# Five GpSimd steps of a state-space layer, each issued as two or three operations in place of one

**Profiler page.** The page is one execution under the profiler, slowest core; times in us unless marked ns, Lnnn a source line. Parts: engine busy times, 40 slices in busy tenths (PEclk is TensorE's granted clock), DMA queues, the critical chain, the costliest instruction groups (busy, mean ns, idle before and its releaser), DMA issues.

```text
span 4300.5 us, 114704 instructions
## 1 busy us (share of the span) xinstructions
PE 3960.3 (92%) x43854; PEld 3308.8 (77%) x43854; DVE 3925.5 (91%) x7376; ACT 3173.7 (74%) x5123; POOL 3523.1 (82%) x2566
## 2 busy tenths in 40 slices
PE   0289999999999999999999999999999999999996
PEld 0168888888888888888888888888888888888885
DVE  8889999999999999999999999999999999999991
ACT  0067778778777877877777787777778778777874
POOL 0168888888888888888888888888888888888885
PEclk9989999999999999999999999999999999999998
DMA  9301111111111111111111111111111111111101
GB/s 390 135 20 41 44 31 46 38 31 46 38 43 34 46 38 31 46 38 41 36 46 38 31 46 38 36 40 42 42 31 46 38 31 46 39 44 32 46 24 34
DMA packets 114795, 213.24 MB, mean 50 GB/s; under 512 B 19664, under 2 KB 86096, under 8 KB 111184
## 3 DMA queue, kind: packets, MB, share of 16 engines
q1 hardware_dynamic: 114256, 205.90, 15.3%
HBM read 155.50 MB, written 50.33 MB: 48 GB/s over the span
## 4 chain that ended last, share of the span: by engine, by line
PE 57%; POOL 23%; issue 14%; DVE 4%; DMA 1%; ACT 0%; POOLq 0%; SPq 0%; DVEq 0%; ACTq 0%
PE shared L1114 16%; PE shared L1158 14%; PE conv L1114 10%; POOL xt L383 4%; POOL L L424 4%; PE shared L1210 4%; POOL yboth L470 3%; PE ybank L1254 3%; PE ybank L1234 3%; POOL CE L415 3%; POOL Xboth L435 3%; POOL ylo L477 3%; PE shared L1200 2%; POOL R L401 2%; DVE yboth L783 2%
## 5 line engine op out<-in xcount | busy, mean ns | idle before, releaser
L401 POOL TENSOR_TENSOR R<-dAs,cst 128x1024 fp32r<-128x1024 f32 x384 | 782.2, 2037 | 267.9 <-PE shared L1210 228.0
L835 DVE SCALAR_TENSOR_TENSOR acc<-conv,wcv,acc 128x504 f32<-128x504 f32 x1152 | 823.4, 729 | 25.4 <-ACT acc L602 21.7
L839 DVE SCALAR_TENSOR_TENSOR acc<-conv,wcv,acc 128x504 f32<-128x504 f32 x1152 | 824.5, 734 | 11.4
L477 POOL TENSOR_TENSOR ylo<-yboth,yhi 128x768 fp32r<-128x768 f32 x256 | 474.4, 1853 | 160.1 <-ACT yhi L552 160.1
L470 POOL TENSOR_TENSOR yboth<-ya,yboth 128x512 f32<-128x512 f32 x384 | 494.8, 1289 | 52.6 <-ACT ya L543 48.2
L424 POOL TENSOR_TENSOR L<-L,G 128x512 f32<-128x512 f32 x384 | 492.4, 1289 | 16.3 <-ACT L L656 16.3
L1114 PE MATMUL conv<-xhi,win_lo 128*128 128x512 f32 (+1 forms) x1344 | 413.8, 416 | 57.5 <-DVE xlo L992 28.9
L552 ACT ACTIVATE yhi<-yboth 128x768 fp32r<-128x768 f32 x256 | 215.9, 844 | 306.3 <-PE shared L1158 289.1
L962 DVE TENSOR_TENSOR yboth<-ybank,Xboth 64x512 f32<-64x512 f32 (+1 forms) x576 | 396.0, 688 | 49.6 <-PE ybank L1254 37.7
L543 ACT ACTIVATE ya<-shared,bet,gam 128x512 f32<-128x512 f32 x384 | 300.2, 782 | 134.1 <-POOL yboth L470 85.6
L1114 PE MATMUL conv<-xlo,win_hi 128*128 128x512 f32 (+1 forms) x1344 | 389.2, 398 | 0.0
(11 more groups left out here) (131 smaller groups left out, 10241.2 us busy)
## 6 DMA issues: line engine op xcount, KB each, us to landing
xt<-in_x_channels_dram SPq DMA_DIRECT2D x64, 768.0 KB, 4.4
xres<-in_x_dram SPq DMA_DIRECT2D x512, 96.0 KB, 2.6
out_dram<-xres SPq DMA_DIRECT2D x512, 96.0 KB, 3.0
yboth<-in_x_channels_dram SPq DMA_DIRECT2D x8, 2048.0 KB, 9.8
acc<-in_x_channels_dram SPq DMA_DIRECT2D x8, 2048.0 KB, 9.8
Xboth<-in_x_channels_dram SPq DMA_DIRECT2D x8, 2048.0 KB, 9.8
yboth<-in_L_conv_W_in_dram SPq DMA_DIRECT2D x2, 790.0 KB, 9.0
Xboth<-in_W_out_dram SPq DMA_DIRECT2D x1, 1152.0 KB, 8.7
```

What stands on the lines that cost most here:

```text
L401: pool.tensor_tensor(R[:, :, :, :].rearrange("p s h l -> p (s h) l"), a, tri.unsqueeze(1).to_broadcast([128, 16, W]), ALU.mult).then_inc(s ...
L477: pool.tensor_tensor(ylo[:, p % 2], yz[:, :, 128 * p:128 * p + 128], yhi[:, p % 2].bitcast(F32), ALU.subtract).then_inc(sem["ylo"], 1)
L835: return dve.scalar_tensor_tensor(out=a[:, :, 1:W], in0=s3[:, :, 0:W - 1], scalar=weight(ky, 0), in1=a[:, :, 1:W], op0=ALU.mult, op1=ALU.add)
L839: return dve.scalar_tensor_tensor(out=a[:, :, 0:W - 1], in0=s3[:, :, 1:W], scalar=weight(ky, 2), in1=a[:, :, 0:W - 1], op0=ALU.mult, op1=A ...
```

**Starting point.**

| | before |
|---|---|
| time, median of three runs | 4304.28 us |
| profiled execution, its time | 4302.28 us |
| profiled execution, its span | 4300.5 us |
| TensorE busy | 3960.3 us (92%) |
| VectorE busy | 3925.5 us (91%) |
| GpSimd busy | 3523.1 us (82%), 2566 instructions |
| ScalarE busy | 3173.7 us (74%) |
| chain that ended last | PE 57%, POOL 23%, issue 14%, DVE 4% |
| mean granted TensorE clock | 0.991 |

**Computes.**

```python
def _L0_conv_ref(x, W_in, W_conv, ...):             # x: (8, 64, 64, 384)
    zxbcdt = x.reshape(8, 4096, 384) @ W_in          # z 768, xBC 800, dt 12
    dt = softplus(dt + dt_bias)
    xBC = silu(depthwise_conv3x3(xBC) + b_conv)      # x_inner 768, B 16, C 16
    A = -exp(A_log)
    y = ssd(x_inner * dt, A * dt, B, C, chunk=64)    # exp(segsum(A*dt)) within a chunk,
                                                     # a state from chunk to chunk
    y = layernorm(y + x_inner * D) * gamma + beta
    return (y * silu(z)) @ W_out

return x + _L0_conv_ref(group_norm(x, 32 groups), ...)
```

**Change tried.** Each of five GpSimd steps becomes several operations on parts of the same tile. The scaling and the shift of the input go from one operation of 1536 columns to three of 512. The decay steps and x times dt go from one of 1024 columns to two of 512. The low part of the gate goes from one of 768 columns to two of 384. Waits stand ahead of the first part, the semaphore is raised by the last part, and the order of the steps stays.

```diff
 def scale_row(n):
-                s = gn_s[:, :, :].rearrange("p k b -> p (k b)").unsqueeze(2).to_broadcast([128, KC * B, W])
-                pool.tensor_tensor(v, v, s, ALU.mult).then_inc(sem["xn"], 1)
+                for k in range(KC):
+                    s = gn_s[:, k, :].unsqueeze(2).to_broadcast([128, B, W])
+                    part = v[:, B * k:B * k + B]
+                    last = pool.tensor_tensor(part, part, s, ALU.mult)
+                last.then_inc(sem["xn"], 1)
 def shift_row(n):      # the same, with gn_t and ALU.add
...
 def decay_steps(r, m):
-                a = dAs[:, r.parity, g, b].rearrange("p s h -> p (s h)").unsqueeze(2).to_broadcast([128, 16, W])
-                pool.tensor_tensor(R[:, :, :, :].rearrange("p s h l -> p (s h) l"), a,
-                                   tri.unsqueeze(1).to_broadcast([128, 16, W]), ALU.mult).then_inc(sem["R"], 1)
+                for s in range(2):
+                    a = dAs[:, r.parity, g, b, s].unsqueeze(2).to_broadcast([128, 8, W])
+                    last = pool.tensor_tensor(R[:, s], a, tri.unsqueeze(1).to_broadcast([128, 8, W]), ALU.mult)
+                last.then_inc(sem["R"], 1)
 def x_dt(r, g):
-                w = dt[:, r.parity, :, 4 * g:4 * g + 4].unsqueeze(3).to_broadcast([128, PR, 4, HD])
-                v = Xd[:, slot].rearrange("p a (h d) -> p a h d", h=4)
-                pool.tensor_tensor(v, v, w, ALU.mult).then_inc(sem["xd"], 1)
+                for p in (0, 2):
+                    w = dt[:, r.parity, p:p + 2, 4 * g:4 * g + 4].unsqueeze(3).to_broadcast([128, 2, 4, HD])
+                    v = Xd[:, slot, p:p + 2].rearrange("p a (h d) -> p a h d", h=4)
+                    last = pool.tensor_tensor(v, v, w, ALU.mult)
+                last.then_inc(sem["xd"], 1)
 def gated_low(q, p):
-                pool.tensor_tensor(ylo[:, p % 2], yz[:, :, 128 * p:128 * p + 128], yhi[:, p % 2].bitcast(F32),
-                                   ALU.subtract).then_inc(sem["ylo"], 1)
+                for m in (0, 3):
+                    last = pool.tensor_tensor(ylo[:, p % 2, m:m + 3], yz[:, m:m + 3, 128 * p:128 * p + 128],
+                                              yhi[:, p % 2, m:m + 3].bitcast(F32), ALU.subtract)
+                last.then_inc(sem["ylo"], 1)
```

More of the change, by code:

```diff
@@ L389, in shift_row @@
                 wait(pool, "xn", n, 1)
-                s = gn_t[:, :, :].rearrange("p k b -> p (k b)").unsqueeze(2).to_broadcast([128, KC * B, W])
-                pool.tensor_tensor(v, v, s, ALU.add).then_inc(sem["xn"], 1)
+                for k in range(KC):
+                    s = gn_t[:, k, :].unsqueeze(2).to_broadcast([128, B, W])
+                    part = v[:, B * k:B * k + B]
+                    last = pool.tensor_tensor(part, part, s, ALU.add)
+                last.then_inc(sem["xn"], 1)
             def decay_steps(r, m):
```

**Outcome.** Slower: a run takes 0.60% more time than it did.

| | before | after |
|---|---|---|
| time, median of four runs each | 4304.45 us | 4330.44 us (4327.44 to 4334.04) |
| ratio to before | | 1.0060, 95% interval 1.0043 to 1.0078 |
| span of the profiled execution | 4300.5 us | 4325.6 us |
| TensorE busy | 3960.3 us | 3960.9 us |
| VectorE busy | 3925.5 us | 3964.6 us |

The kernel is 26 us slower. GpSimd has 1088 more instructions (17 in each of 64 rows) and 149 us more of busy time, so only about a sixth of what was added to GpSimd arrived in the time. TensorE's work and clock did not change.

The account below looks back on a forecast made before the run. A row was taken as bound by GpSimd, then TensorE; three added GpSimd operations behind the last idle gap cost 0.45 us a row, 29 us in 64 rows: 4304 + 29 = 4333 us, range 4306 to 4362.

Parts of the forecast that it names:

- What bounds the loop: Steady loop: some 24 us of GpSimd, then some 38 us of gapless TensorE; added GpSimd operations cost only in the former.
- The price of an added operation: All five GpSimd steps: two halves take 198 ns more, less about 0.04 us overlap, so about 0.15 us each.
- Which operations count: GpSimd stretch: only three added operations behind the last idle gap count, 0.45 us a row, 29 us in 64 rows.
- The size of the gap: GpSimd idles 0.23 us for VectorE and 0.48 for ya; these 0.71 us swallow 0.45 from decay step and scaling.
- What is added in TensorE's stretch: There GpSimd waits for others, so added operations, the shift of the input too, should be absorbed at no cost.
- The way to the other side: Shorter GpSimd operations let VectorE in earlier; 1 us a row freed would give 4269 us; chance of faster 0.08.

**Why the prediction was right.**

The forecast was 4333 us, from 4306 to 4362, and slower; the time is 4330.44 us.

- **What bounds the loop.** The forecast said that a row is some 24 us of GpSimd followed by some 38 us of TensorE without a gap, and that only the GpSimd part could grow. The GpSimd part grew by 0.41 us a row and TensorE's by 0.01, and 0.42 us in the 62 to 64 rows is 26 to 27 us: the whole difference.
- **The price of an added operation.** About 0.15 us was estimated, from 1904 ns for 1024 columns against 1051 for 512, less the overlap. From start to start x times dt went from 1.86 us to 2.01, the decay step from 1.87 to 2.01, the low part from 1.81 to 1.94: 0.15, 0.14 and 0.13 us, together 0.42 in place of 0.45. That 0.03 us a row, 2 us in all, is most of the 2.6 us between the forecast and the time.
- **Which operations count.** This was the step that decided the number. The decay step and the scaling at the head of the GpSimd stretch were said to cost nothing, since GpSimd then waited 0.23 us for VectorE and 0.48 us for ya, which comes from TensorE through ScalarE. After the change the first gate product, which waits for ya, starts exactly as long after the decay step as before (6.39 us). With only the three steps behind the gap (x times dt of the first head group, the fourth decay step, the first low part) whole again the kernel took 4304.81 us, as fast as the kernel before beside it (4305.39), although 14 of the 17 added operations were still there; with only those three in two operations each it took 4331.12 us. This is the main cause of the measured outcome: three added GpSimd operations a row, behind the last gap, 0.42 us.
- **The size of the gap** was put too small: it was 0.90 us and not 0.71, as the kernel with only the scaling cut, into twelve operations, showed: the scaling became 1.59 us longer and the row only 0.69. The forecast left out a third idle time of 0.08 us and the overlap of about 0.04 us that each closed idle time brings. Since the change put only 0.43 us into the gap, the forecast did not suffer.
- **What is added in TensorE's stretch** was said to be absorbed. It is: 11 of the 17 added operations of a row stand there, and the kernel that kept them all, with only the three late steps whole, lost nothing. GpSimd's waits show where room was: over the run, from before to after the change, the decay steps' waits for TensorE fell from 228.0 to 179.7 us, the low parts' waits for ScalarE from 160.1 to 142.0 us and those for the layer norm's statistics from 62.6 to 46.6 us. The waits of GpSimd after (engine, tile and line <- what it waited for: us in total, times, the longest):

```profile
POOL R L408 <- PE shared L1221: 179.7, 141, 6.8
POOL ylo L487 <- ACT yhi L563: 142.0, 129, 4.2
POOL vare L462 <- DVE mv L997: 46.6, 63, 3.6
```

- **The way to the other side** was that shorter GpSimd operations would let VectorE in earlier. VectorE does wait so, as the last section shows, and it did not matter: in the steady rows, from 300 to 4170 us, no work of VectorE stands on the chain, before or after the change, and its busy time even rose by 39 us. That this rise did not cause the loss either is shown by the kernel with only the scaling cut, into twelve operations, which lost 48.7 us with 6 us more of VectorE, and by that with the three late steps whole, which lost nothing with 17 us more.

**What to carry to other kernels.**

Cutting a GpSimd operation into parts cost about the same for each added part here (0.13 to 0.15 us, with parts of 128 to 512 columns), and what that was worth in time was decided by the place of each one. To predict it, follow the chain of waits through the stretch in which the engine is on it, find the last wait there that ends independently of the engine, and count what stands behind it in full. A wait that is released by another engine on a path of its own is room in which work is free, up to its length: the kernel that put 123 us of extra GpSimd busy time into such room ran at the speed of before. An engine's busy share (82 or 85% here) tells neither where that room is nor how much.

**What the runs showed of the hardware that was not expected.**

Some of VectorE's small operations, the steps of the softplus on 48 columns, lasted until a GpSimd operation ended, and cutting the GpSimd operations only moved these waits. The timeline after, VectorE beside the low part of the gate that started at 2089.33:

```profile
2089.54 0.86 DVE L914 TENSOR_TENSOR sm<-sm 128x48 f32<-128x48 f32 x1
```

The mean part of the low part takes 1016 ns, so the first ended at about 2090.35, and this product (sm) ended at 2090.40; before, the product in this place (from 2076.66) took 1.42 us and ended at 2078.08, with the whole low part. Its mean fell from 1377 to 840 ns, and that of the step that writes dt from 798 to 229, but others rose in their place. The groups of two small VectorE steps after:

```profile
L920 DVE SCALAR_TENSOR_TENSOR sm<-sm 128x48 f32<-128x48 f32 x256 | 100.2, 391 | 8.9
L929 DVE TENSOR_TENSOR dA<-dt,negA 128x48 f32<-128x48 f32 x64 | 53.6, 838 | 0.0
```

Before, they took 209 and 192 ns. What such a step takes beyond some 0.2 us goes with the GpSimd operation that it meets: of the 64 times that the product of the timeline above ran (L903 before, L914 after), it took more than 0.3 us in 62, before as after, and each of these ended 0.06 to 0.07 us after a GpSimd operation had ended. The Trainium skill, "SBUF — State Buffer", section "Who interferes with whom", says that a VectorE instruction with two SBUF inputs contends with a GpSimd instruction that reads SBUF, that the ports which they share are an exclusive lock, and that the order of issue decides which of the two blocks; the trace agrees, with 1.42 us beside the whole operation and 0.86 beside the half.

It also happens the other way round. After, a decay step of two parts took 2.83 us in place of 2.04; VectorE was in an operation with two SBUF inputs when it started:

```profile
2049.35 1.76 DVE L1003 TENSOR_TENSOR xlo<-xt,xhi 128x1536 fp32r<-128x1536 f32 x1 [0.62 <-ACT xhi L571]
2050.18 2.83 POOL L408 TENSOR_TENSOR R<-dAs,cst 128x512 fp32r<-128x512 f32 x2 [2.27 <-PE shared L1221]
```

The VectorE operation ended at 2051.11, and the two parts took until 2053.01, about the length of two undisturbed ones from there. This is so all along: after the change 63 parts of decay steps started inside this VectorE subtraction, and every one ended 0.90 us after it. The traces fit such a wait in both directions; no run took one of the two engines' operations away to prove it.
